# Context chunks loaded straight into the value buffer, and the last keys of head 0 scored from the turned buffer

## The chip, the cores and the metric

The kernel runs as one program on the 8 NeuronCores of a Trainium2 chip. Each core takes 128 of the 1,024 query rows and all 6,404 context rows. No core talks to another. The metric is the device time of the slowest core in microseconds, the median over runs.

## The reference

It is a gated cross-attention block followed by a mixture of experts, on 4 x 256 rows of 256 numbers:

```
q = layernorm(x) @ Wq + bq            # 16 heads of 16
k, v = ctx @ Wkv + bkv                # ctx: 6404 rows of 256
q, k: rounded to 8 bits per row and head; v: rounded to 8 bits per column
p = softmax(q k^T / 4);  p rounded to 0..255
x1 = x + tanh(g) * ((p @ v) @ Wp + bp)
y  = x1 + tanh(g2) * moe(layernorm(x1))   # 64 experts, top 8, and a shared one
```

## The kernel before, in words

**Stage one** goes over the context in 13 chunks of 512 rows, the last of 260. For each chunk SyncE loads it in float32 (`load`). ScalarE copies a high part (`split_high`, `ctx_hi`), VectorE and GpSimd subtract it for the low part, one half of the depth each (`split_low`, `ctx_lo`). TensorE multiplies high and low parts in three products each: keys into `pk` (`project_k`, `pk`), values with the depth on the partitions into `pv` (`project_v`). VectorE quantises the keys (`quantise`): maximum, scale, reciprocal, rounding to `kint`, and back to `kq`. GpSimd splits `kq` into three bfloat16 parts (`split_keys`). TensorE turns the three parts so that the head dimension is on the partitions (`turn_keys`, into `pt`), ScalarE copies them into one of two buffers `turned` (`take_turned`), and two transfers leave from there: ScalarE issues the store to device memory (`store`, 768 KB a chunk), SyncE issues the copies of heads 0 and 1 straight into their key buffers `kT` (`near`). ScalarE also adds the bias to the values and writes them as `vT` (`take_v`), and VectorE takes their maxima.

In the loop of stage one TensorE works on `project_k(c)`, `project_v(c - 1)`, `turn_keys(c - 1)`. `project_k(c)` waits for VectorE's `kint` of chunk c - 1. ScalarE's order is `take_v(c)`, `split_high(c + 3)`, `take_turned(c)`, `store(c)`; `take_turned(c)` waits until store and copies of chunk c - 2 have landed. VectorE's is `quantise(c)`, the maxima, `split_low(c + 2)`. The raw chunk has three buffers (`ctxc`), so `load(c)` waits for both low splits of chunk c - 3, and SyncE issues `load(c)` only after `near(c - 5)`, which waits for the turned chunk.

**The passage**: the values are rounded to 8 bits with their column scales (`rounding`, five pieces on ScalarE and three on GpSimd), TensorE turns them (`turn_values`, 13 turns, spread over the steps of the scores by `VTURNS`), ScalarE keeps them (`keep_values`, seven copies), GpSimd unpacks them into `v`.

**Stage two** goes over 16 heads in pieces of the keys: 772 columns, five times 1,024, and 512. For each TensorE computes the scores (`scores`), VectorE copies them out of PSUM and takes the maximum (line 1121). The step is numbered seven times the head plus the piece. Per head ScalarE takes the exponential (`exp`, line 613), and packed bytes are turned, unpacked by GpSimd and weighed with the values. VectorE may write the scores of head u only when the exponential of head u - 2 is done. ScalarE's order in the passage is the first roundings with `take_turned` of the last chunk between them, three `keep_values`, `exp(0)`, the other `keep_values`, `exp(1)`. The keys of head u from 2 on come from device memory into the key buffer that head u - 2 has left (`load_head`).

**Stage three** is the projection, the router and the experts. The change does not touch it.

Of the kernel before, what the change touches and what calls it, by code (L numbers as in the profile page):

```python
# [22 lines left out]
P = 128  # L23
# [8 lines left out]
RAW = 3  # L32
NEAR = 2
PARTS = 3
# [77 lines left out]
def program(nc, io):  # L112
    with ExitStack() as ctx:
# [11 lines left out]
        def size(specs):  # L125
# [14 lines left out]
            ("qT", [P, H, P], BF16),  # L140
        ])
        def split_specs(a, b):
# [7 lines left out]
              ("qturn", [P, KD, P], BF16), ("qscale", [P, H], F32), ("qinv", [P, H], F32),  # L150
              ("ctxc2", [P, KD, KC], F32)],
             [("v", [P, H, VT, HD], BF16)],
# [7 lines left out]
            ([("ctxc0", [P, KD, KC], F32), ("ctxc1", [P, KD, KC], F32), ("ctx_hi", [P, CTXS, KD, KC], F32R), ("ctx_lo", [P, CTXS, KD, KC], F32R),  # L160
# [3 lines left out]
            ([("vT0", [P, NK], F32)], [("e8", [P, 2, NK], U8), ("words", [P, 2, NC, P], U32)],  # L164
             split_specs(3, 6)),
            ([("vT1", [P, NK], F32)], [("pT", [P, 2, VT, P], BF16)], split_specs(6, SETS)),
# [23 lines left out]
        for stage, specs in zip(stages, banks):  # L190
# [8 lines left out]
        wp, wps, bp, gates, tgates, router, qT = (  # L199
            kept[n] for n in ("wp", "wps", "bp", "gates", "tgates", "router", "qT"))  # L200
# [4 lines left out]
        ctxc = [pre[f"ctxc{n}"] for n in range(RAW)]  # L205
# [4 lines left out]
        vT = [pre["vT0"], pre["vT1"]]  # L210
# [20 lines left out]
        ctx_in = [sem(f"ctx_in{n}") for n in range(RAW)]  # L231
# [43 lines left out]
        VTURNS = [0] * 2 + [1] * NC  # L275
# [23 lines left out]
        def rounding(k, piece):  # L299

            a, w = VPS[piece]
            return vint[:, k, a:a + w], vT[k][:, a:a + w], vinv[:, k:k + 1]
# [32 lines left out]
        def _(sp):  # L335
            def load(c):
                if c >= RAW:
                    sp.wait_ge(lo0_ready, c - RAW + 1)
                    sp.wait_ge(lo1_ready, c - RAW + 1)
                w = width(c)  # L340
                sp.dma_start(ctxc[c % RAW][:, :, 0:w],
                             io["ctx"][c * D * KC:c * D * KC + D * w].rearrange("(p k n) -> p k n", p=P, k=KD)
                             ).then_inc(ctx_in[c % RAW], 16)
# [28 lines left out]
            sp.dma_start(ctxc[0][:, :, 0:D], first[:, :, 0:D]).then_inc(first_in, 16)  # L372
            sp.dma_start(bk, io["bkv"][:, 0:D].broadcast_to([PARTS, D])).then_inc(bk_in, 16)
            sp.dma_start(ctxc[0][:, :, D:KC], first[:, :, D:KC]).then_inc(ctx_in[0], 16)
# [8 lines left out]
            for c in range(RAW, NC):  # L383
                load(c)
                if c >= 4:
                    near(c - 4)
                if c == 8:
                    for dst, src in ((wp[:, :, :], io["Wp"].rearrange("(k p) n -> p k n", p=P)),
                                     (bp[:, :], io["bp"].broadcast_to([P, D])),
                                     (gates[:, 0:1], io["g_xattn"].broadcast_to([P, 1])),  # L390
                                     (gates[:, 1:2], io["g_ffn"].broadcast_to([P, 1])),
                                     (router[:, :, :], io["router"].rearrange("(k p) n -> p k n", p=P))):
                        sp.dma_start(dst, src).then_inc(ffn_in, 16)
                if c == 11:
# [25 lines left out]
        def _(pool):  # L420
# [3 lines left out]
            pool.memset(kT[:, :, :].rearrange("p a n -> p (a n)").bitcast(U32), 0).then_inc(made, 1)  # L424

            def split_low(c):
                pool.wait_ge(hi_ready, c + 1)
                at = slice(0 if c else D, width(c))
                pool.tensor_tensor(ctx_lo[:, c % CTXS, 1, at], ctxc[c % RAW][:, 1, at],  # L429
                                   ctx_hi[:, c % CTXS, 1, at].bitcast(F32), ALU.subtract).then_inc(lo1_ready, 1)  # L430
# [54 lines left out]
            pool.wait_ge(v_rounded_act, 3)  # L485
# [39 lines left out]
        def _(act):  # L525
            def split_high(c):
                act.wait_ge(ctx_in[c % RAW], 16 * (c // RAW + 1))
# [3 lines left out]
                nc.scalar.copy(ctx_hi[:, c % CTXS, :, at], ctxc[c % RAW][:, :, at]).then_inc(hi_ready, 1)  # L531

            def take_v(c):
                act.wait_ge(v_ready, c + 1)
                for k in range(KD):
                    nc.scalar.activation(vT[k][:, c * KC:c * KC + width(c)], v_out(c, k),  # L536
                                         ACT.Identity, bias=bv[:, k:k + 1]).then_inc(v_taken, 1)

            def take_turned(c):
                act.wait_ge(turned_ready, c + 1)  # L540
                if c >= 2:
                    act.wait_ge(stored[c % 2], 16 * (c // 2))
# [13 lines left out]
            nc.scalar.copy(ctx_hi[:, 0, :, 0:D], ctxc[0][:, :, 0:D]).then_inc(hi_first, 1)  # L556
# [10 lines left out]
            for c in range(NC):  # L567
# [27 lines left out]
            for n, (k, piece) in enumerate(((0, 0), (0, 3), (1, 3), (0, 1), (0, 2))):  # L595
# [32 lines left out]
            exp(1)  # L628
            for u in range(2, H - 1):
# [62 lines left out]
        def _(pe):  # L692
# [98 lines left out]
            def turn_values(n):  # L791
# [3 lines left out]
                pe.wait_ge(v_rounded_act, (1, 4, 5, 3)[piece])  # L795
                if piece < 3:
                    pe.wait_ge(v_rounded_pool, piece + 1)
# [12 lines left out]
            def scores(u, c):  # L810
# [56 lines left out]
            for u in range(H):  # L867
                for c in range(NSC):
                    if c == 0 and u >= NEAR:
                        pe.wait_ge(heads_in[u % 2], 16 * (u // 2))  # L870
                    if u == 0:
                        for n in range(-(-SCS[c][0] // KC), -(-sum(SCS[c]) // KC)):
                            pe.wait_ge(near_in[n % 2], 16 * NEAR * (n // 2 + 1))
                    scores(u, c)
# [116 lines left out]
        def _(dve):  # L991
# [7 lines left out]
            def split_low(c):  # L999
                dve.wait_ge(hi_ready, c + 1)  # L1000
                at = slice(0 if c else D, width(c))
                nc.vector.tensor_tensor(ctx_lo[:, c % CTXS, 0, at], ctxc[c % RAW][:, 0, at],  # L1002
# [5 lines left out]
            nc.vector.tensor_tensor(ctx_lo[:, 0, :, 0:D], ctxc[0][:, :, 0:D], ctx_hi[:, 0, :, 0:D].bitcast(F32),  # L1008
# [34 lines left out]
            def quantise(c):  # L1043
# [4 lines left out]
                if c == 8:  # L1048
                    dve.wait_ge(q_taken, 1)
# [17 lines left out]
            def v_maxima(c):  # L1067
                dve.wait_ge(v_taken, KD * (c + 1))
                for k in range(KD):
                    done = nc.vector.tensor_reduce(vm[:, k, c:c + 1], vT[k][:, c * KC:c * KC + width(c)], AX.X, ALU.max,  # L1070
                                                   apply_absolute_value=True)
                done.then_inc(v_max, 1)
# [177 lines left out]
```

## Time and profile before

| what | us |
|---|---|
| median of 3 runs | 314.89 |
| lowest and highest of them | 312.62 and 320.85 |
| the profiled execution's own time | 314.26 |
| span of its slowest core, core 4 | 312.3 |
| busy in that span: TensorE, VectorE, ScalarE, GpSimd | 266.8, 258.6, 212.9, 207.2 |

The span goes from the first to the last instruction of a core; the time of the execution lies 1.96 us above that of the slowest core. The spans of the eight cores go from 301.6 to 312.3 us, so it matters which core a row is from: where nothing else is said, it is core 4.

### The profile page before, as it was taken

The page shows a single profiled execution, that of the slowest core. Times are in us where ns is not written, and L with a number is a line of the kernel's source. Part 1 is how long each engine was busy: PE and PEld are TensorE (multiplying, and loading weights), DVE is VectorE, ACT ScalarE, POOL GpSimd, SP SyncE. Part 2 cuts the span into 40 slices and gives each one's busy share as a digit, 9 for nine tenths or more (in the row PEclk, how much of TensorE's full clock was granted, in tenths as well). Part 3 has the DMA queues.
Part 4 walks back from the last instruction along what each step waited for, and adds up shares of the span by engine and source line. Part 5 has one row for each costly group of instructions (what it writes and reads, how often), then busy time and mean ns, then how long its engine had stood idle before and what let it go on. Part 6 is the DMA issues. An engine that isn't in the chain of part 4 may idle for free.

```text
span 312.3 us, 6211 instructions; the slowest of 8 cores (301.6 to 312.3 us)
## 1 busy us (share of the span) xinstructions
PE 266.8 (85%) x2468; PEld 204.2 (65%) x2468; DVE 258.6 (83%) x453; ACT 212.9 (68%) x228; POOL 207.2 (66%) x145
## 2 busy tenths in 40 slices
PE   1678899899899896377988888888888799999996
PEld 1667788787788784143655555555555598788885
DVE  1699968898797987499999999999999997676631
ACT  3450434714454367689999999999999997876632
POOL 8459574575767549269777888889988893452221
PEclk9999999999999999789799999999999899999999
DMA  6910299999599946644788888854452009980000
GB/s 162 251 66 2 72 169 197 201 195 171 171 164 232 184 87 128 72 82 80 182 179 183 179 182 183 192 94 82 79 92 43 0 8 289 323 318 3 1 0 17
DMA packets 21954, 41.51 MB, mean 133 GB/s; under 512 B 3811, under 2 KB 17798, under 8 KB 21254
## 3 DMA queue, kind: packets, MB, share of 16 engines
q1 hardware_dynamic: 10918, 31.09, 43.0%
q10 hardware_dynamic: 11008, 10.03, 18.0%
q8 instruction: 19, 0.31, 0.4%
q14 instruction: 9, 0.07, 0.1%
HBM read 29.72 MB, written 10.16 MB: 128 GB/s over the span
## 4 chain that ended last, share of the span: by engine, by line
DVE 42%; PE 33%; DMA 12%; ACT 6%; SPq 3%; issue 2%; ACTq 1%; POOL 0%; DVEq 0%; POOLq 0%
DVE s L1121 32%; DMA ctxc<-in_ctx 9%; PE pacc L976 5%; DMA kT<-turned 2%; PE pt L753 2%; PE pgu L87 2%; PE pgu L85 2%; PE pgu L86 2%; PE pk L85 2%; ACT e L613 2%; PE pv L85 2%; ACT turned L545 2%; PE pv L87 2%; DVE kint L1057 2%; PE pv L86 2%
## 5 line engine op out<-in xcount | busy, mean ns | idle before, releaser
L1121 DVE TENSOR_SCALAR_CACHE_REDUCE s<-ps 128x1024 f32<-128x1024 f32 (+2 forms) x112 | 118.2, 1106 | 6.9 <-PE ps L822 6.9
L494 POOL TENSOR_SCALAR pT<-words 128x2048 bf16<-128x2048 uint8 (+1 forms) x56 | 86.8, 1575 | 16.9 <-ACT words L621 16.8
L613 ACT ACTIVATE e<-s,bias,sq 128x6404 uint8<-128x6404 f32 x15 | 85.9, 5725 | 3.2 <-DVE bias L1112 3.1
L822 PE MATMUL ps<-kT,qT 128*128 128x512 bf16 (+1 forms) x208 | 64.7, 388 | 20.9 <-DVE s L1121 11.3
L439 POOL TENSOR_TENSOR kr<-kq 128x1024 f32<-128x1024 f32 (+1 forms) x13 | 24.4, 1874 | 30.8 <-DVE kq L1064 30.7
L822 PEld LDWEIGHTS ps<-kT,qT 128*128 128x128 bf16 x208 | 14.1, 99 | 41.6 <-DVE s L1121 26.8
L536 ACT ACTIVATE vT<-pv,bv 128x512 f32<-128x512 f32 (+1 forms) x25 | 15.6, 675 | 32.4 <-PE pv L87 31.7
L85 PE MATMUL pk<-wkv_hi,ctx_hi 128*128 128x256 f32 x94 | 30.6, 326 | 6.6 <-DVE kint L1057 6.6
L861 PEld LDWEIGHTS po<-v,pT 128*128 128x128 bf16 (+1 forms) x832 | 27.8, 96 | 7.4
L844 PEld LDWEIGHTS pw<-ident,e 128*128 128x128 f32 x184 | 24.4, 150 | 10.5 <-issue 1.6
L844 PE MATMUL pw<-ident,e 128*128 128x128 f32 x184 | 29.5, 289 | 1.3 <-ACT words L621 1.1
L520 POOL TENSOR_TENSOR act_in<-gu,share 128x256 f32<-128x256 f32 (+1 forms) x17 | 12.0, 713 | 26.0 <-DVE gu L1206 25.9
L861 PE MATMUL po<-v,pT 128*128 128x16 bf16 (+1 forms) x832 | 28.2, 169 | 0.0
L442 POOL TENSOR_TENSOR klo<-kr 128x1024 bf16<-128x1024 f32 (+1 forms) x13 | 26.5, 2041 | 1.0
L531 ACT CAST ctx_hi<-ctxc 128x1024 fp32r<-128x1024 f32 (+2 forms) x13 | 12.8, 982 | 20.1 <-DMA ctxc<-in_ctx 20.1
L86 PE MATMUL pk<-wkv_lo,ctx_hi 128*128 128x256 f32 x94 | 26.3, 280 | 0.0
L87 PE MATMUL pk<-wkv_hi,ctx_lo 128*128 128x256 f32 x94 | 26.3, 279 | 0.0
L1162 DVE TENSOR_TENSOR w_lo<-w,w_hi 128x1024 fp32r<-128x1024 f32 x14 | 17.2, 1232 | 7.9 <-ACT w_hi L657 7.8
L85 PEld LDWEIGHTS pk<-wkv_hi,ctx_hi 128*128 128x128 f32 x94 | 18.3, 195 | 7.7 <-issue 7.6
L1002 DVE TENSOR_TENSOR ctx_lo<-ctxc,ctx_hi 128x512 fp32r<-128x512 f32 (+2 forms) x13 | 14.3, 1101 | 10.5 <-ACT ctx_hi L531 10.4
L429 POOL TENSOR_TENSOR ctx_lo<-ctxc,ctx_hi 128x512 fp32r<-128x512 f32 (+2 forms) x13 | 19.1, 1466 | 5.8 <-ACT ctx_hi L531 5.8
L545 ACT COPY turned<-pt 128x1536 uint32<-128x1536 uint32 (+1 forms) x13 | 18.1, 1390 | 6.8 <-PE pt L753 5.2
(190 smaller groups left out, 629.4 us busy)
## 6 DMA issues: line engine op xcount, KB each, us to landing
w<-in_experts SPq DMA_DIRECT2D x16, 768.0 KB, 8.8
kT_parts<-turned ACTq DMA_DIRECT2D x12, 768.0 KB, 10.0
kT<-kT_parts SPq DMA_DIRECT2D x14, 600.4 KB, 7.1
ctxc<-in_ctx SPq DMA_DIRECT2D x11, 512.0 KB, 8.6
kT<-turned SPq DMA_DIRECT2D x24, 48.0 KB, 7.3
wkv<-in_Wkv SPq DMA_DIRECT2D x2, 256.0 KB, 5.5
ctxc<-in_ctx SPq DMA_DIRECT2D x2, 256.0 KB, 4.3
kT_parts<-turned ACTq DMA_DIRECT2D x1, 390.0 KB, 8.1
```

What stands on the lines that cost most here:

```text
L85: nc.tensor.matmul(out, a_hi, b_hi, start=start, stop=False)
L86: nc.tensor.matmul(out, a_hi, b_lo, start=False, stop=False)
L87: return nc.tensor.matmul(out, a_lo, b_hi, start=False, stop=stop)
L439: pool.tensor_tensor(flat(kr1[:, b])[:, 0:n], flat(kq[:, b])[:, 0:n], split_view(kq, b)[:, 0:n], ALU.subtract).then_inc(rest_ready, 1)
L442: pool.tensor_tensor(klo[b][:, :, :].rearrange("p i d -> p (i d)")[:, 0:n], flat(kr1[:, b])[:, 0:n], split_view(kr1, b)[:, 0:n], ALU.subtr ...
L494: nc.gpsimd.tensor_scalar(*unpacking(u % 2, g), 1.0, 0.0, ALU.mult, ALU.add).then_inc(unpacked, 1)
L545: nc.scalar.copy(turned[:, c % 2].bitcast(U32)[:, :, :, 0:w], pt[:, :, :, :].bitcast(U32)[:, :, :, 0:w]).then_inc(turned_taken, 1)
L613: nc.scalar.activation(e8[:, u % 2, :], s[:, u % 2, :], ACT.Exp, bias=bias[:, u % 2:u % 2 + 1], scale=sq[:, u:u + 1], accum_out=sums[:, u: ...
L822: mm = nc.tensor.matmul(ps[:, piece_buffer(u, c), b - a:b - a + m], qT[:, u, :], kT[:, u % 2, b:b + m], start=True, stop=True)
L844: mm = nc.tensor.transpose(out[0:m, (t % 4) * P:(t % 4 + 1) * P], ew[:, t * P:t * P + m], ident[:, :])
L861: mm = nc.tensor.matmul(po[:, u * HD:(u + 1) * HD], pT[0:m, u % 2, t, :], v[0:m, u, t, :], start=(t == 16 * order[0]), stop=(t == min(16 * ...
L1121: nc.vector.tensor_scalar(s[:, j, a:a + w], ps[:, piece_buffer(u, c), 0:w], 1.0, None, ALU.mult, ALU.max, accum_out=smax[:, j, c:c + 1]).t ...
```

## The change

Four things are done.

1. The raw chunks lose their three buffers. Chunk c is loaded into the place in `vT` where its own values will be written later, and `load` has no wait. All 13 loads, and the small weights for later stages, are issued ahead of the first `near`. `vT` becomes one buffer; one instruction takes both maxima of a chunk.
2. The last 260 columns of head 0 are not copied into its key buffer. They are scored from the turned buffer with queries `q0` that are zero outside head 0's 16 rows, in three products, one for each part. `q0` costs a fill on GpSimd and a copy on ScalarE.
3. Head 2 is loaded in three transfers: the first 11 chunks from device memory, chunks 11 and 12 from the turned buffers. The first no longer waits for the stores of the last two chunks.
4. The buffers of stage two change places: `v` and `pT` lie over `vT`, the packed bytes and words over `turned`. So GpSimd waits for the roundings before it unpacks values, and ScalarE waits for stores and copies before it takes the first words. The value turns move to later steps, and the rounding of the last 260 columns of one half goes from ScalarE to GpSimd.

```diff
-RAW = 3
+HELD = 2
+STORES = 1
...
+        vT = pre["vT"]
+
+        def raw(c, at):
+
+            return vT[:, :, c * KC + at.start:c * KC + at.stop]
...
-        VTURNS = [0] * 2 + [1] * NC
+        VTURNS = [0] * 4 + [1] * 4 + [2, 1, 2] + [1] * 4
...
             def load(c):
-                if c >= RAW:
-                    sp.wait_ge(lo0_ready, c - RAW + 1)
-                    sp.wait_ge(lo1_ready, c - RAW + 1)
                 w = width(c)
-                sp.dma_start(ctxc[c % RAW][:, :, 0:w],
+                sp.dma_start(raw(c, slice(0, w)),
...
-                for u in range(NEAR):
+                for u in range(0 if c < NC - 1 else 1, NEAR):
...
-            for c in range(RAW, NC):
+            for c in range(3, NC):
                 load(c)
-                if c >= 4:
-                    near(c - 4)
-                if c == 8:
-                    for dst, src in ((wp[:, :, :], ...
+            for dst, src in ((wp[:, :, :], ...
+                sp.dma_start(dst, src).then_inc(ffn_in, 16)
+            for c in range(NC):
+                near(c)
+                if c == 7:
                     sp.wait_ge(q_stored, 16 * PARTS)
...
-            for c in range(NC - 4, NC):
-                near(c)
             for b in range(2):
-                sp.wait_ge(stored[b], 16 * len(range(b, NC, 2)))
-            for u in range(2, 5):
+                sp.wait_ge(stored[b], STORES * 16 * len(range(b, NC - HELD, 2)))
+            sp.wait_ge(scored, NSC)
+            at = (NC - HELD) * KC
+            sp.dma_start(kT[0:QR, 0, 0:at],
+                         kT_d[0, 2 * HD:3 * HD, :, 0:at].rearrange("d t n -> (d t) n")).then_inc(heads_in[0], 16)
+            for c in range(NC - HELD, NC):
+                sp.dma_start(kT[0:QR, 0, c * KC:c * KC + width(c)],
+                             turned[2 * HD:3 * HD, c % 2, :, 0, 0:width(c)]).then_inc(heads_in[0], 16)
...
+            pool.memset(q0[:, :].bitcast(U32), 0).then_inc(made, 1)
...
-            for piece in range(3):
-                out, values, inverse = rounding(1, piece)
+            for k, piece in ((1, 0), (1, 3), (1, 1), (1, 2)):
+                out, values, inverse = rounding(k, piece)
...
-            for b in range(2):
-                pool.wait_ge(stored[b], 16 * len(range(b, NC, 2)))
-                pool.wait_ge(near_in[b], 16 * NEAR * len(range(b, NC, 2)))
+            pool.wait_ge(v_rounded_act, len(VPS))
...
+                    act.wait_ge(made, 5)
+                    nc.scalar.copy(q0[0:HD, :], pq[0:HD, 0:KC // 8].bitcast(BF16)).then_inc(q_taken, 1)
...
-            for n, (k, piece) in enumerate(((0, 0), (0, 3), (1, 3), (0, 1), (0, 2))):
+            for n, (k, piece) in enumerate(((0, 0), (0, 3), (0, 1), (0, 2))):
...
+            for b in range(2):
+                act.wait_ge(stored[b], STORES * 16 * len(range(b, NC, 2)))
+                act.wait_ge(near_in[b], 16 * (NEAR * len(range(b, NC, 2)) - (b == (NC - 1) % 2)))
...
-                    m = min(KC, a + w - b)
+                    m = min(KC, a + w - b) - (LASTW if n == NSC - 1 else 0)
                     mm = nc.tensor.matmul(ps[:, piece_buffer(u, c), b - a:b - a + m], qT[:, u, :],
                                           kT[:, u % 2, b:b + m], start=True, stop=True)
+                if n == NSC - 1:
+                    pe.wait_ge(turned_taken, NC)
+                    for part in range(PARTS):
+                        mm = nc.tensor.matmul(ps[:, piece_buffer(u, c), w - LASTW:w], q0[:, :],
+                                              turned[:, (NC - 1) % 2, part, 0, 0:LASTW],
+                                              start=(part == 0), stop=(part == PARTS - 1))
...
-                for k in range(KD):
-                    done = nc.vector.tensor_reduce(vm[:, k, c:c + 1], vT[k][:, c * KC:c * KC + width(c)], AX.X, ALU.max,
+                nc.vector.tensor_reduce(vm[:, :, c:c + 1], vT[:, :, c * KC:c * KC + width(c)], AX.X, ALU.max,
```

## Rows read from the trace of the kernel before

**Rows 1.** Span and mean granted TensorE clock of each core.
```profile
core 1: 307.1 us, clock 0.989
...
core 4: 312.3 us, clock 0.978
...
core 7: 305.5 us, clock 0.978
```

**Rows 2.** Who waited for whom: us in total, times, longest.
```profile
ACT ctx_hi L531 <- DMA ctxc<-in_ctx: 20.1, 9, 4.1
...
PE pk L85 <- DVE kint L1057: 6.6, 5, 2.4
```

**Rows 3.** Chain of waits from 55 to 135 us: start, duration, what.
```profile
67.49 12.86 DMA ctxc<-in_ctx
```

**Rows 4.** TensorE in time order: start, duration, operation, idle before and releaser.
```profile
34.51 0.36 PE L85 MATMUL pk<-wkv_hi,ctx_hi 128*128 128x256 f32 x1 [1.39 <-DVE kint L1057]
...
61.02 0.36 PE L85 MATMUL pk<-wkv_hi,ctx_hi 128*128 128x256 f32 x1 [1.26 <-DVE kint L1057]
...
77.19 0.36 PE L85 MATMUL pk<-wkv_hi,ctx_hi 128*128 128x256 f32 x1 [0.76 <-DVE kint L1057]
...
84.88 0.27 PE L753 MATMUL pt<-identb,kq 128*128 128x128 bf16 x2 [1.31 <-ACT turned L545]
...
102.30 0.36 PE L85 MATMUL pk<-wkv_hi,ctx_hi 128*128 128x256 f32 x1 [0.80 <-DVE kint L1057]
```

**Rows 5.** TensorE of core 7 in time order.
```profile
34.50 0.36 PE L85 MATMUL pk<-wkv_hi,ctx_hi 128*128 128x256 f32 x1 [1.12 <-DVE kint L1057]
```

**Rows 6.** ScalarE of core 7 in time order.
```profile
115.71 2.00 ACT L600 ACTIVATE vint<-vT,vinv 128x2048 int8<-128x2048 f32 x1 [0.68 <-ACT turned L545]
...
127.59 5.72 ACT L613 ACTIVATE e<-s,bias,sq 128x6404 uint8<-128x6404 f32 x1
```

**Rows 7.** ScalarE of core 4 in time order.
```profile
47.85 1.44 ACT L545 COPY turned<-pt 128x1536 uint32<-128x1536 uint32 x1
...
120.69 2.00 ACT L600 ACTIVATE vint<-vT,vinv 128x2048 int8<-128x2048 f32 x1 [0.68 <-ACT turned L545]
...
124.06 4.70 ACT L600 ACTIVATE vint<-vT,vinv 128x260 int8<-128x260 f32 x4 [0.68 <-ACT turned L545]
...
133.86 0.59 ACT L606 COPY vwords<-pw 128x512 uint32<-128x512 uint32 x1 [3.31 <-PE pw L805]
134.56 5.72 ACT L613 ACTIVATE e<-s,bias,sq 128x6404 uint8<-128x6404 f32 x1
...
142.42 5.72 ACT L613 ACTIVATE e<-s,bias,sq 128x6404 uint8<-128x6404 f32 x1 [0.34 <-DVE bias L1112]
```

**Rows 8.** TensorE of core 4 in the passage.
```profile
128.48 1.01 PE L822 MATMUL ps<-kT,qT 128*128 128x512 bf16 x2 [3.23 <-DMA kT<-turned]
...
131.72 0.61 PE L822 MATMUL ps<-kT,qT 128*128 128x512 bf16 x1 [1.80 <-DMA kT<-turned]
132.12 0.64 PE L805 MATMUL pw<-ident,vint 128*128 128x128 f32 x2
132.54 0.85 PE L822 MATMUL ps<-kT,qT 128*128 128x512 bf16 x2
```

**Rows 9.** VectorE of core 4 in the passage.
```profile
133.43 0.96 DVE L1121 TENSOR_SCALAR_CACHE_REDUCE s<-ps 128x772 f32<-128x772 f32 x1 [0.17 <-PE ps L822]
```

**Rows 10.** Windows: length, busy us of five engines, PEclk, DMA share, GB/s.
```profile
8.00:16.00 8.00, 5.75 (x27) 5.24 (x28) 5.28 (x10) 3.33 (x4) 3.90 (x3) 1.00 0.92 248
...
24.00:32.00 8.00, 7.03 (x49) 6.00 (x50) 7.79 (x12) 0.27 (x2) 7.84 (x5) 1.00 0.01 2
...
128.00:130.00 2.00, 1.44 (x4) 0.59 (x4) 0.47 (x1) 1.28 (x3) 0.00 (x0) 0.57 0.66 59
```

**Rows 11.** GpSimd at the start, in time order.
```profile
8.75 0.96 POOL L429 TENSOR_TENSOR ctx_lo<-ctxc,ctx_hi 128x256 fp32r<-128x256 f32 x1 [1.40 <-ACT ctx_hi L531]
```

**Rows 12.** DMA issues: kind, count, KB each, median us to landing.
```profile
kT<-kT_parts SPq DMA_DIRECT2D x14, 600.4 KB, 7.1
```

More of the change, by code:

```diff
@@ L198, in program @@
                               "last_sums"))
-        wp, wps, bp, gates, tgates, router, qT = (
-            kept[n] for n in ("wp", "wps", "bp", "gates", "tgates", "router", "qT"))
+        wp, wps, bp, gates, tgates, router, qT, q0 = (
+            kept[n] for n in ("wp", "wps", "bp", "gates", "tgates", "router", "qT", "q0"))
         turned, h, hT, wq, bq, qf, qint, qturn, qscale, qinv = (
@@ L204, in program @@
         bk, bkr, bkl = (early[:, n * D:(n + 1) * D] for n in range(3))
-        ctxc = [pre[f"ctxc{n}"] for n in range(RAW)]
         ctx_hi, ctx_lo, kq, kr1 = (pre[n] for n in ("ctx_hi", "ctx_lo", "kq", "kr1"))
@@ L230, in program @@
             sem(n) for n in ("x_in", "wk_in", "wv_in", "bk_in", "bv_in", "q_in", "ffn_in"))
-        ctx_in = [sem(f"ctx_in{n}") for n in range(RAW)]
+        ctx_in = [sem(f"ctx_in{n}") for n in range(NC)]
         first_in, hi_first, lo_first = sem("first_in"), sem("hi_first"), sem("lo_first")
@@ L371, in _ @@
             first = io["ctx"][0:D * KC].rearrange("(p k n) -> p k n", p=P, k=KD)
-            sp.dma_start(ctxc[0][:, :, 0:D], first[:, :, 0:D]).then_inc(first_in, 16)
+            sp.dma_start(raw(0, slice(0, D)), first[:, :, 0:D]).then_inc(first_in, 16)
             sp.dma_start(bk, io["bkv"][:, 0:D].broadcast_to([PARTS, D])).then_inc(bk_in, 16)
-            sp.dma_start(ctxc[0][:, :, D:KC], first[:, :, D:KC]).then_inc(ctx_in[0], 16)
+            sp.dma_start(raw(0, slice(D, KC)), first[:, :, D:KC]).then_inc(ctx_in[0], 16)
             sp.dma_start(ident[:, :], io["eye"]).then_inc(bk_in, 16)
@@ L382, in _ @@
             sp.dma_start(bq[:, :], io["bq"].broadcast_to([P, D])).then_inc(q_in, 16)
-            for c in range(RAW, NC):
+            for c in range(3, NC):
                 load(c)
-                if c >= 4:
-                    near(c - 4)
-                if c == 8:
[L388 to L394, printed above, removed]
+            for dst, src in ((wp[:, :, :], io["Wp"].rearrange("(k p) n -> p k n", p=P)),
+                             (bp[:, :], io["bp"].broadcast_to([P, D])),
+                             (gates[:, 0:1], io["g_xattn"].broadcast_to([P, 1])),
+                             (gates[:, 1:2], io["g_ffn"].broadcast_to([P, 1])),
+                             (router[:, :, :], io["router"].rearrange("(k p) n -> p k n", p=P))):
+                sp.dma_start(dst, src).then_inc(ffn_in, 16)
+            for c in range(NC):
+                near(c)
+                if c == 7:
                     sp.wait_ge(q_stored, 16 * PARTS)
@@ L397, in _ @@
                     sp.dma_start(qT[0:QR, :, :], qT_d.rearrange("g (h d) t n -> (d t) (g h) n", d=HD)).then_inc(q_loaded, 16)
-            for c in range(NC - 4, NC):
-                near(c)
             for b in range(2):
-                sp.wait_ge(stored[b], 16 * len(range(b, NC, 2)))
-            for u in range(2, 5):
+                sp.wait_ge(stored[b], STORES * 16 * len(range(b, NC - HELD, 2)))
[7 more added lines that the diff above has]
+            for b in range(2):
+                sp.wait_ge(stored[b], STORES * 16 * len(range(b, NC, 2)))
+            for u in range(3, 5):
                 load_head(u)
@@ L530, in split_high @@
                 at = slice(0 if c else D, width(c))
-                nc.scalar.copy(ctx_hi[:, c % CTXS, :, at], ctxc[c % RAW][:, :, at]).then_inc(hi_ready, 1)
+                nc.scalar.copy(ctx_hi[:, c % CTXS, :, at], raw(c, at)).then_inc(hi_ready, 1)
             def take_v(c):
@@ L555, in _ @@
             act.wait_ge(first_in, 16)
-            nc.scalar.copy(ctx_hi[:, 0, :, 0:D], ctxc[0][:, :, 0:D]).then_inc(hi_first, 1)
+            nc.scalar.copy(ctx_hi[:, 0, :, 0:D], raw(0, slice(0, D))).then_inc(hi_first, 1)
             split_high(0)
@@ L628, in _ @@
             exp(1)
+            for b in range(2):
+                act.wait_ge(stored[b], STORES * 16 * len(range(b, NC, 2)))
+                act.wait_ge(near_in[b], 16 * (NEAR * len(range(b, NC, 2)) - (b == (NC - 1) % 2)))
             for u in range(2, H - 1):
@@ L794, in turn_values @@
                 piece = t // 4
-                pe.wait_ge(v_rounded_act, (1, 4, 5, 3)[piece])
-                if piece < 3:
-                    pe.wait_ge(v_rounded_pool, piece + 1)
+                pe.wait_ge(v_rounded_act, (1, 3, 4, 2)[piece])
+                pe.wait_ge(v_rounded_pool, (1, 3, 4, 2)[piece])
                 if n == 0:
@@ L869, in _ @@
                     if c == 0 and u >= NEAR:
-                        pe.wait_ge(heads_in[u % 2], 16 * (u // 2))
+                        pe.wait_ge(heads_in[u % 2], 16 * (u // 2 + (HELD if u % 2 == 0 else 0)))
                     if u == 0:
-                        for n in range(-(-SCS[c][0] // KC), -(-sum(SCS[c]) // KC)):
+                        for n in range(-(-SCS[c][0] // KC), min(-(-sum(SCS[c]) // KC), NC - 1)):
                             pe.wait_ge(near_in[n % 2], 16 * NEAR * (n // 2 + 1))
+                    if u == 1 and c == NSC - 1:
+                        pe.wait_ge(near_in[(NC - 1) % 2], 16 * (NEAR * ((NC - 1) // 2 + 1) - 1))
                     scores(u, c)
```

37 lines of the change are left out of this document (16 added, 21 removed).

## The prediction, written before the changed kernel was run

> **What bounds the kernel now.** Times are of the profiled execution. I read the spans of the cores first, then who waited for whom, then the chain of waits, then the engines in order of time at two places.
>
> The time is that of the slowest core. Core 4 sets it with a span of 312.3 us, while core 7 at the same clock needs 305.5 [rows 1]. ScalarE of core 4 waits 20.1 us in nine places for context chunks, and TensorE waits 6.6 us in five places for VectorE's quantisation [rows 2]. The chain shows why a chunk comes late: SyncE issues it only behind the copy of turned keys of an earlier chunk and five weight loads, and then it needs 12.86 us [rows 3]. The late chunk delays the high split on ScalarE, that delays the low split on VectorE, which stands ahead of the next quantisation, and TensorE cannot overwrite the projected keys until that is done. In the loop over chunks this leaves four holes on TensorE, 1.26, 0.76, 1.31 and 0.80 us, sum 4.13 [rows 4]; the hole of 1.39 ahead of 34.51 belongs to the start and is on core 7 too (1.12), which has no later one [rows 5].
>
> Core 7 is thus the kernel without late chunks. From the fourth chunk's key projection to the first rounding of values it needs 115.71 - 34.50 = 81.21 us [rows 5, 6]; core 4 needs 120.69 - 34.51 = 86.18 [rows 4, 7]. The difference is 4.97 us: the four holes and 0.84 of smaller pieces.
>
> Then comes the passage to the scores. TensorE waits 3.23 us for the copy of chunk 11 and 1.80 for that of chunk 12 [rows 8]. VectorE starts head 1's first piece at 133.43, 0.17 after TensorE gave it free [rows 9]. After that VectorE and ScalarE run in step, with about 7.9 us from the first exponential (134.56) to the second (142.42) [rows 7], and nothing of the change reaches the rest but its starting time.
>
> **The change, part by part.** Loads: ten of them lose the wait for a free buffer and the place behind the copies. SyncE issues them right behind the projection weights of the queries. They are 4.9 MB, and 0.45 MB of weights follow. In 8 to 16 us the queues moved 248 GB/s, in 24 to 32 us they moved 2 [rows 10]. About 4.7 MB are left at 16 us; at 248 GB/s they are in by 35 us, when the loop has only reached its fourth chunk. Every later chunk then waits in SBUF. Each row of 4 KB becomes two of 2 KB at the destination; for that I take no cost up to half the rate (bound below). Gain on core 4: 4.97, between 4.13 (the holes alone) and 6.6 (all quantisation waits). I take 4.97 because the pair of cores measures it directly. The stores of 768 KB a chunk no longer share the queues with loads; no further gain is taken, as core 7 waits for neither.
>
> Small additions: ScalarE copies 16x128 queries into q0 in chunk 6. Its price lies between nothing and the 0.59 of a copy of 128x512 [rows 7], and the cover is the slack that the removed chunk waits leave on ScalarE (20.1 us); without it, it would be 0.6 once. VectorE's wait in chunk 8 for it is long met. GpSimd's fill of q0 stands ahead of its first low split, which begins after 1.40 us of waiting [rows 11]; a fill a hundredth of the keys' buffer fits in. The two maxima in one instruction save at most a start-up each; VectorE is not the limit of the chunks, so nothing. GpSimd takes a value rounding of 260 columns from ScalarE, at most a quarter of a us in ScalarE's 4.70 [rows 7], hidden as shown below.
>
> Passage: the end of head 0 no longer waits for chunk 12's copy (1.80), but for the turned buffer, which ScalarE fills before chunk 11's copy lands, so that wait is gone. Three products of 260 columns replace one. Chunk 11's copy still gates piece 5. Let L be its landing (128.45). The rates of this stretch are 0.40 for a product (131.72 to 132.12) and 0.42 for a value turn (132.12 to 132.54) [rows 8]. From L on: piece 5 0.8, turn 0.4, piece 6 with its three parts 0.8, turn 0.4, piece 7 0.6; VectorE begins head 1 at about L + 3.3, now 133.43 = L + 5.0. That is 1.7 for VectorE. But the value turns are later: the sixth ends behind piece 8, at about L + 5.3, the third keep-copy takes 0.59, and the first exponential starts at L + 5.9, against 134.56 = L + 6.1 now. ScalarE then holds exponential 2 at about L + 13.8 (now 13.97). Head 3's first piece overwrites what exponential 2 reads until 142.42 + 5.72 = 148.14; VectorE comes to it two heads of some 7.7 us after 133.43, at about 148.9. So it has 0.8 of slack there, and keeps about 0.9 of its 1.7. The granted clock was 0.57 in 128 to 130 us [rows 10] after TensorE had stood idle for 3.23; now it stands idle for about 5 before L, so I leave the low level in. Bounds: nothing, if ScalarE's lateness passes on in full; and 4.3, if chunk 11's copy lands early and only ScalarE's own work is left: 120.69 to exponential 1 is 13.87 now, and without waits 3.37 + 4.45 + 3 x 0.59 = 9.6 [rows 7]. I take 0.9, nearest the row of this core; core 7 takes 11.88 for the same stretch [rows 6].
>
> Head 2: one transfer becomes three, issued from about L + 2.3 instead of 4.0, some 0.6 us apart. One of this size takes 7.1 us [rows 12], so all are in at about L + 10.5; the first score of head 2 is due near L + 11. Nothing, at worst 1 us. The wait of GpSimd for stores and copies before it unpacks values goes; its next wait is for the keep-copies, which are ScalarE's. Nothing again.
>
> Sum for core 4: 312.3 - 4.97 - 0.9 = 306.4. Next could be core 1, at 307.1 without late chunks [rows 1]; its passage gains as well, so it ends at 305 to 306. 306.4 and the 1.96 around the span (314.26 - 312.3) give 308.4 us. The profiled 314.26 is 0.6 under the median of 314.89, so the forecast is 0.979 of the median. A measurement of this kernel can tell about 2% from no change, 308.6 to 321.2.
>
> **Rivals.** First, the passage gives nothing: exponential 1, the transfers for head 2 or the low clock eat the 0.9 and up to 1.5 more. For it: exponential 1 hangs on the third keep-copy already (3.31 us of waiting [rows 7]) and its turns move later. Against: all three have some slack. 309 to 311.5.
>
> Second, the end of chunk waits does not show, since another core or the copies and stores that gate the turned buffers set the pace: ScalarE would wait for store and copy of chunk c-2 where it waited for chunk c+3. Against it stands core 7, which has the same stores. 311.5 to 315.
>
> Third, chunk 11's copy lands 2 to 3 us sooner on the slow cores, and the passage gives 3 to 4 on them. Then core 1 is the bound: 303 to 305.
>
> Fourth, slower: the burst is the mechanism. Copies of chunks 0 and 1 are issued on the same queue behind all loads, and ScalarE may write the third turned chunk (at 47.85 now [rows 7]) only when chunk 0's copy is in. TensorE's next turn of keys waits for that write. At 248 GB/s the burst is over at 35 us. It starts to cost when it lasts beyond 47 us, a rate of 4.7 MB in 31 us, 151 GB/s; to end beyond 321.2 it must eat 5.9 + 6.9 = 12.8 us, so last to 60 us: 107 GB/s, with the eight cores loading together. The rows show 248 with eight cores loading at once, and no lower rate where loads alone were under way.
> The Trainium skill (DMA: Bandwidth & Descriptors, Queues, rings and completion order) says that each engine takes the descriptors of one issuing engine's ring in order: the copies cannot overtake the loads. By that rule this rival has the right order of events, and its cost is all a matter of the rate; the chain of this trace, where a chunk waits behind a copy, agrees with the order in the other direction.
>
> **How the numbers follow.** Forecast (both gains, 305 to 309): 0.50. Passage eaten: 0.17. No gain from the chunks: 0.15. Larger passage: 0.08. Slower by over 2%: 0.08. Unnamed, within 2%: 0.02. About 0.37 of the forecast's 0.50 lies under 308.6, so faster by over 2% is 0.37 + 0.08 = 0.45, within 2% 0.47, slower 0.08. The range must leave out no more than 0.2: from 304 to 315 it omits the slower case and the tails of the large gain and of the no-gain case.
>
> **What would show it.** Right: no wait of ScalarE for context on any core; 81 us from the fourth key projection to the first rounding on core 4 too; DMA busy from 8 to 35 us and then only stores and copies; head 1 begins 3 to 3.5 us after chunk 11's copy; first exponential not much earlier than 6 us after it. Wrong: waits for stores or copies ahead of turned copies in 40 to 60 us (the burst), TensorE waiting for head 2's transfers, or the slowest core changed with the sum of the others unmoved.

## The result and the profile after

The changed kernel takes 310.05 us in the median of 20 runs (lowest 307.97), the kernel before 315.08 in 20. The ratio of the two is 0.9853, with a 95% interval of 0.9829 to 0.9877: 1.5% faster, less than the 2% that I had called tellable. The profiled execution took 310.5 us, forecast were 308.4. In some executions of either kernel one die is slower at a lower clock: the medians include them, the ratio does not.

The spans of the cores, with their granted clock, against [rows 1]:

```profile
core 1: 308.5 us, clock 0.972
...
core 4: 307.4 us, clock 0.978
core 5: 308.6 us, clock 0.977
...
core 7: 305.5 us, clock 0.988
```

Core 4 lost 4.9 us of its span, core 7 nothing, and core 1 went from 307.1 up to 308.5. So the change took and gave. Two stretches of each core's trace show where. The first goes from the fourth chunk's key projection to the first rounding of values (stage one), the second from there to the first exponential (the passage):

| core | 0 | 1 | 2 | 3 | 4 | 5 | 6 | 7 |
|---|---|---|---|---|---|---|---|---|
| stage one before | 82.1 | 82.1 | 82.6 | 81.2 | 86.2 | 86.6 | 81.2 | 81.2 |
| stage one after | 81.3 | 81.3 | 81.3 | 81.3 | 81.3 | 81.3 | 81.3 | 81.3 |
| passage before | 11.5 | 11.6 | 11.1 | 10.4 | 13.9 | 14.2 | 11.5 | 11.9 |
| passage after | 12.6 | 15.5 | 13.1 | 13.5 | 13.7 | 15.3 | 13.3 | 14.0 |

**Stage one** is now the same on all cores. The windows of core 5 (length, busy time of TensorE, its weight loads, VectorE, ScalarE, GpSimd, clock, DMA share, GB/s) show the burst, over by about 32 us, at 298 GB/s in the mean of the three windows, where [rows 10] had 248 in the first:

```profile
8.00:16.00 8.00, 6.32 (x41) 5.66 (x40) 5.59 (x8) 2.62 (x3) 2.28 (x3) 1.00 0.98 306
16.00:24.00 8.00, 4.71 (x28) 3.74 (x27) 7.69 (x11) 4.62 (x6) 4.86 (x3) 1.00 1.04 367
24.00:32.00 8.00, 7.64 (x41) 6.95 (x42) 7.82 (x10) 0.00 (x0) 7.84 (x5) 0.79 0.94 221
```

The waits of core 5 answer [rows 2]; those for context that are left are the two of the start:

```profile
ACT ctx_hi L535 <- DMA vT<-in_ctx: 6.2, 2, 4.3
...
PE pk L86 <- DVE kint L1073: 4.5, 2, 3.7
```

**The passage** is longer on seven of eight cores. On core 5, ScalarE in order of time, as [rows 7]:

```profile
116.04 2.00 ACT L606 ACTIVATE vint<-vT,vinv 128x2048 int8<-128x2048 f32 x1 [0.68 <-ACT turned L549]
...
126.88 0.59 ACT L612 COPY vwords<-pw 128x512 uint32<-128x512 uint32 x1 [3.18 <-PE pw L813]
...
131.35 5.73 ACT L619 ACTIVATE e<-s,bias,sq 128x6404 uint8<-128x6404 f32 x1
...
138.75 5.74 ACT L619 ACTIVATE e<-s,bias,sq 128x6404 uint8<-128x6404 f32 x1
```

and TensorE, as [rows 8]:

```profile
125.41 1.01 PE L830 MATMUL ps<-kT,qT 128*128 128x512 bf16 x2 [6.08 <-DMA kT<-turned]
126.22 0.63 PE L813 MATMUL pw<-ident,vint 128*128 128x128 f32 x2
126.64 0.42 PE L830 MATMUL ps<-kT,qT 128*128 128x252 bf16 x1
...
129.85 0.98 PE L813 MATMUL pw<-ident,vint 128*128 128x128 f32 x4
```

Head 0's end no longer waits for chunk 12, the second wait of [rows 8] is gone. But chunk 11's copy, issued right after its turned copy, still gates piece 5 of the scores, which starts 9.4 us after the first rounding, where it was 7.8 on cores 4 and 5. TensorE stands idle for 6.08 us, and it then works at the low level for another 5 us. In the windows of the same core the clock is half the full one until 130 us:

```profile
122.00:124.00 2.00, 0.00 (x0) 0.00 (x0) 0.00 (x0) 1.71 (x1) 0.00 (x0) 0.50 0.98 92
...
126.00:128.00 2.00, 2.00 (x10) 1.46 (x10) 1.49 (x3) 0.59 (x1) 0.37 (x1) 0.50 0.00 0
128.00:130.00 2.00, 2.00 (x8) 1.19 (x7) 1.70 (x6) 0.58 (x1) 1.78 (x3) 0.50 0.46 89
```

"Chunk 11's copy" is in truth two transfers of 48 KB, one for head 0 and one for head 1, and they fare differently. The store and head 0's copy leave in the same moment, 0.65 us ahead of the first rounding; head 1's copy leaves 0.6 us later, behind the store. The transfers issued on core 5 at 115.39 us, with the time from issue to landing last:

```profile
kT_parts<-turned ACTq DMA_DIRECT2D x1, 768.0 KB, 9.8
kT<-turned SPq DMA_DIRECT2D x1, 48.0 KB, 2.6
```

and the one issued at 116.00:

```profile
kT<-turned SPq DMA_DIRECT2D x1, 48.0 KB, 9.3
```

From 116.4 to 119.0 us SyncE's queue (q1) moved the packets of one copy and no more, 64 in number, while the store's queue moved 542:

```profile
q10 hardware_dynamic: 542, 0.56, 80.9%
q1 hardware_dynamic: 64, 0.05, 14.1%
```

Both copies count into one semaphore (`near_in`), and TensorE waits for both before piece 5 of head 0, which reads only the first. On all eight cores head 0's copy is in 1.7 to 2.6 us after the first rounding starts; head 1's needs 7.4 to 9.4 us and lands within 0.4 us of the store. So TensorE waits for a transfer that head 0 does not need. No run gave the two copies semaphores of their own; that it would end the wait with the stores left in place is not shown.

The store itself is slower than before: 7.8 to 9.9 us from issue to landing, 4.9 to 8.6 in the kernel before. The pair of copies was complete there after 4.4 to 7.7 us (mean 6.1), now after 7.4 to 9.4 (mean 8.4).

### The profile page after: what moved, and what is told of

Its sections match the earlier page's. It is cut to its first block, busy times and chain, and to the rows that moved or that the text cites. A ratio compares the mean times of both kernels' runs of the same rounds, so it can differ in the third digit from the quotient of the medians.

```text
span 308.6 us, 6199 instructions; the slowest of 8 cores (303.4 to 308.6 us)
## 1 busy us (share of the span) xinstructions
PE 264.0 (86%) x2471; PEld 202.9 (66%) x2471; DVE 259.3 (84%) x440; ACT 211.8 (69%) x228; POOL 206.7 (67%) x147
## 4 chain that ended last, share of the span: by engine, by line
PE 45%; DVE 42%; DMA 5%; ACT 4%; issue 2%; SPq 1%; POOL 0%; DVEq 0%; POOLq 0%
DVE s L1135 33%; PE pt L762 5%; PE pacc L992 5%; PE pk L86 3%; PE pv L86 3%; PE pv L87 3%; PE pv L88 3%; DMA kT<-turned 3%; PE pk L87 3%; PE pk L88 3%; DMA vT<-in_ctx 2%; PE pgu L86 2%; PE pgu L88 2%; PE pgu L87 2%; ACT e L619 2%
## 5 line engine op out<-in xcount | busy, mean ns | idle before, releaser
L830 PE MATMUL ps<-kT,qT 128*128 128x512 bf16 (+2 forms) x208 | 63.4, 382 | 22.8 <-DVE s L1135 12.5
L86 PE MATMUL pk<-wkv_hi,ctx_hi 128*128 128x256 f32 x94 | 31.3, 333 | 6.2 <-DVE kint L1073 4.5
L858 PEld LDWEIGHTS pw<-ident,e 128*128 128x128 f32 x184 | 22.6, 141 | 11.7 <-issue 2.0
L858 PE MATMUL pw<-ident,e 128*128 128x128 f32 x184 | 27.7, 273 | 2.8 <-ACT vwords L612 1.5
L449 POOL TENSOR_TENSOR klo<-kr 128x1024 bf16<-128x1024 f32 (+1 forms) x13 | 28.0, 2151 | 1.0
L87 PE MATMUL pk<-wkv_lo,ctx_hi 128*128 128x256 f32 x94 | 27.0, 287 | 0.0
L86 PE MATMUL pv<-ctx_hi,wkv_hi 128*128 128x512 f32 (+1 forms) x50 | 20.7, 414 | 0.1
L627 ACT COPY words<-pw 128x512 uint32<-128x512 uint32 x40 | 20.7, 586 | 0.0
L436 POOL TENSOR_TENSOR ctx_lo<-vT,ctx_hi 128x512 fp32r<-128x512 f32 (+2 forms) x13 | 16.7, 1286 | 5.8 <-ACT ctx_hi L535 5.7
```

The source lines that it names most:

```text
L86: nc.tensor.matmul(out, a_hi, b_hi, start=start, stop=False)
L87: nc.tensor.matmul(out, a_hi, b_lo, start=False, stop=False)
L449: pool.tensor_tensor(klo[b][:, :, :].rearrange("p i d -> p (i d)")[:, 0:n], flat(kr1[:, b])[:, 0:n], split_view(kr1, b)[:, 0:n], ALU.subtr ...
L627: nc.scalar.copy(*taking(u, g)).then_inc(packed_taken, 1)
L858: mm = nc.tensor.transpose(out[0:m, (t % 4) * P:(t % 4 + 1) * P], ew[:, t * P:t * P + m], ident[:, :])
```

## The experiments

The question was why the passage grew. Theory A: the stores of chunks 11 and 12 hold chunk 11's copies. Theory B: something in the copies or the new transfers does. Theory C: the later value turns are to blame. "Landing" is the start of head 0's piece 5 on TensorE, counted from the start of the first rounding. It is the landing of the pair only where TensorE waited for it; in runs 1, 5, 6, 11 and 12, and on three cores of runs 8 and 10, the pair was in earlier. "Passage" is as in the table. Runs 1 to 4 and 9 to 12 were made on one chip, 5 to 8 on another. The control, run 9, was made together with runs 10 to 12; beside runs 1 to 4 it is compared across two sessions.

**1. The stores moved behind head 2's transfers.**

```diff
             take_turned(NC - 2)
-            store(NC - 2)
...
                     take_turned(NC - 1)
-                    store(NC - 1)
...
+            for c in range(NC - HELD, NC):
+                sp.wait_ge(turned_taken, c + 1)
+                sp.dma_start(kT_d[...], turned[...]).then_inc(stored[c % 2], 16)
             for b in range(2):
                 sp.wait_ge(stored[b], STORES * 16 * len(range(b, NC, 2)))
```

> The changed kernel with the stores of chunks 11 and 12 issued by SyncE behind the three transfers for head 2, no longer by ScalarE right after the turned copy. Theory A (the copy of chunk 11 lands 9 to 10 us after its turned copy because it shares engines and memory with the stores issued at the same moment): it now lands 2.5 to 4 us after, near 119 us, first exponential 9.6 to 11 us after the first rounding where it is 12.6 to 15.5 now, and the time falls by 3 to 5 us against the changed kernel, to about 306. Theory B (the wait is inside the copy itself or behind something else on its queue): landing and time stay as they are, 310.

Measured: 311.21 us, ratio 0.9861 (0.9813 to 0.9909). Piece 5 starts after 4.41 us on all cores and the passage is 8.8. Yet the time is not lower. VectorE and TensorE of core 5:

```profile
117.85 1.22 DVE L1137 TENSOR_SCALAR_CACHE_REDUCE s<-ps 128x1024 f32<-128x1024 f32 x1
...
119.23 0.59 PE L832 MATMUL ps<-kT,qT 128*128 128x512 bf16 x2 [0.33 <-DMA kT<-turned]
...
143.85 1.68 PE L832 MATMUL ps<-kT,qT 128*128 128x512 bf16 x4 [7.66 <-DMA kT<-kT_parts]
```

Each of the two copies now lands 2.2 us after its issue, so both are in 2.9 us after the first rounding starts. The row names the DMA, but piece 5 waits here for VectorE, which frees its buffer by copying piece 3 until 119.07; that is why the 4.41 is the same on every core. Theory A holds for the landing, B falls. But head 3's load waits for all stores, and these now land late: SyncE issues it at 135.8, and TensorE waits 7.66 us for it. Six us won in the passage are lost between the first and the fourth exponential (29 to 31 us instead of 22.7).

**2. Value turns in their old steps**, `VTURNS = [0] * 2 + [1] * NC`.

> The changed kernel with the value turns in the steps of the kernel before (from step 2 on, one a step). Theory A (the stores hold chunk 11's copy, and only what follows its landing is ordered by the turns): the first keep-copy comes about 1 us sooner after the last rounding and the first exponential 0.5 to 1 us sooner, time 0 to 1 us less than the changed kernel. Theory C (the later turns are what lost the passage): first exponential 11.5 us after the first rounding again on most cores, time 2 to 3 us less, about 307.5.

Measured: 309.47, ratio 0.9818 (0.9773 to 0.9863), against 309.91 of the control (run 9) on the same chip. Passages of 11.1 to 14.6, landings of 7.3 to 10.1. The turns are worth 0.4 us by the medians and 1.5 by the ratios, with intervals that overlap; the copies stay late, so theory C falls as the main cause.

**3. Head 0's end and head 2 as before**, with early loads.

> The changed kernel with head 0's end copied to its key buffer and scored from there, and head 2 loaded whole after all stores, as before; the early loads, the new places of the buffers and the later value turns stay. Theory A: chunk 11's copy still lands 9 to 10 us after its turned copy, so this part of the change did not make it late; chunk 12's copy adds up to 2 us, time 310 to 312. Theory B (the fewer and split transfers made it late): the landing comes back to 5 to 8 us after the turned copy, time 308 to 310.

Measured: 311.49, ratio 0.9884 (0.9834 to 0.9934). The landing stays late (6.1 to 9.9), and chunk 12's copy adds a wait of 0.3 to 2.4. TensorE of core 7, the slowest:

```profile
126.31 1.01 PE L821 MATMUL ps<-kT,qT 128*128 128x512 bf16 x2 [6.57 <-DMA kT<-turned]
...
128.45 0.61 PE L821 MATMUL ps<-kT,qT 128*128 128x512 bf16 x1 [0.70 <-DMA kT<-turned]
```

The new way of heads 0 and 2 is worth about 1.6 us by the medians (311.49 to 309.91) and 0.5 by the ratios, within the intervals, and did not make the landing late.

**4. Loads in their old places on the queue**, without the waits for buffers.

```diff
-            for c in range(3, NC):
-                load(c)
+            load(3)
+            load(4)
+            for c in range(5, NC):
+                near(c - 5)
+                load(c)
```

> The changed kernel with the loads issued in the order of the kernel before, each from chunk 5 on behind the copies of chunk c - 5, but into their new homes and without the wait for a buffer. Theory A with cores in step (early loads bring all cores to the first rounding within 2 us, so their stores meet): ScalarE waits for chunks again on some cores, the first roundings spread over 5 us or more, and the landing of chunk 11's copy varies with it, 5 to 8 us on cores that are early; time 312 to 315. If the free buffers rather than the place on the queue were the cure: no wait for chunks, time 310 as the changed kernel.

Measured: 312.66, ratio 0.9902 (0.9864 to 0.994). ScalarE waits for context again, on core 4:

```profile
ACT ctx_hi L538 <- DMA vT<-in_ctx: 13.9, 9, 3.0
```

Stage one is 83.6 and 83.4 us on cores 4 and 5. Before they were 86.2 and 86.6, in the changed kernel 81.3, so the free buffers alone cure about half of it on these cores and the place on the queue is the other half, by one execution of each. The first roundings spread over 3.1 us, less than expected. Cores 2 and 3 differ most. Core 3 rounds first at 114.92, core 2 at 117.40:

```profile
119.50 0.60 PE L833 MATMUL ps<-kT,qT 128*128 128x512 bf16 x2 [1.28 <-DMA kT<-turned]
```

is core 3 (landing 4.58), and

```profile
125.15 1.01 PE L833 MATMUL ps<-kT,qT 128*128 128x512 bf16 x2 [4.45 <-DMA kT<-turned]
```

is core 2 (7.75). Core 3, ahead of its neighbour, gets its copies early.

**5. Head 3 loaded like head 2**, on top of run 1.

```diff
+            sp.wait_ge(scored, 2 * NSC)
+            sp.dma_start(kT[0:QR, 1, 0:at], kT_d[0, 3 * HD:4 * HD, :, 0:at]...).then_inc(heads_in[1], 16)
+            for c in range(NC - HELD, NC):
+                sp.dma_start(kT[0:QR, 1, ...], turned[3 * HD:4 * HD, c % 2, ...]).then_inc(heads_in[1], 16)
             for b in range(2):
                 sp.wait_ge(stored[b], STORES * 16 * len(range(b, NC, 2)))
-            for u in range(3, 5):
-                load_head(u)
+            load_head(4)
```

> The changed kernel with the stores of chunks 11 and 12 behind head 2's transfers (as in x_late_stores), and head 3 loaded like head 2: 11 chunks from device memory, two from the turned buffers, without a wait for the last stores. Theory A (stores beside the copy of chunk 11 cost the passage, and in x_late_stores the wait only moved to head 3, whose load waited for them): first exponential 8.8 us after the first rounding as there, and 22.7 instead of 29 to 31 us from the first to the fourth exponential; span 300 to 302, time 302 to 305. Theory A2 (the stores' traffic must be paid somewhere, whichever transfer it meets): head 3's first score waits again, 3 us or more, time 306 to 310.

Measured: 307.99, ratio 0.985 (0.9806 to 0.9894). Between both expectations: the passage is 8.8 on every core, head 3 waits 1.6 to 4.2 us. TensorE of core 6:

```profile
139.43 1.68 PE L838 MATMUL ps<-kT,qT 128*128 128x512 bf16 x4 [4.14 <-DMA kT<-turned]
```

The load no longer waits for the stores, but it is under way together with them, which fits theory A2: bytes that leave the copies of chunk 11 alone meet the next transfer.

**6. The same with the loads in their old places.**

> As x_h3, but the context loads are issued in the order of the kernel before, behind the copies of chunk c - 5. It shows what the early loads are worth when the passage is the same on all cores. If the late chunks cost the slowest core what the prediction took from core 4 and 7 (5 us): 4 to 6 us above x_h3. If only the missing buffers cost and not the place on the queue: no difference. x_late_loads lay 2 to 3 above the changed kernel, so 2 to 3 if both effects simply add.

Measured: 308.08, ratio 0.9864 (0.9814 to 0.9914): no difference to run 5. The number of the second expectation holds, its reason does not: stage one of cores 0 and 1 is 83.0 and 83.6 instead of 80.5, so the loads still cost there; but cores 6 and 7 go without any wait at head 3, while in run 5 the fourth exponential comes 24.2 us or more after the first on all eight (22.65 and 23.28 here on cores 6 and 7). Why the medians meet is open: with early loads all cores bring their transfers at once, which fits, and is not shown.

**7. The store of chunk 11 behind the first rounding** in ScalarE's order.

```diff
             take_turned(NC - 2)
-            store(NC - 2)
...
                 if n == 1:
+                    store(NC - 2)
                     take_turned(NC - 1)
```

> The changed kernel with ScalarE issuing the store of chunk 11 only after its first rounding, 2 us after the copies of chunk 11 are issued instead of at the same moment; all else as it is. Theory A in its sharp form (what counts is which of the two is issued first): the copy lands 4.4 to 5 us after the first rounding starts, first exponential at 9 to 10, no new wait at head 3, time 304 to 306. In its blunt form (the completion of the copy still waits behind the bytes of a store issued while it is under way): landing at 6 to 9 as now, time 308 to 310.

Measured: 309.75, ratio 0.9911 (0.9874 to 0.9947). The edit did not do what the expectation says. The store stands behind the rounding, but ScalarE issues it while the rounding still runs, 0.01 us after the first copy. Core 1:

```profile
113.51 2.01 ACT L606 ACTIVATE vint<-vT,vinv 128x2048 int8<-128x2048 f32 x1
113.64 3.17 SPq L351 DMA_DIRECT2D kT<-turned  x3
113.65 0.60 ACTq L554 DMA_DIRECT2D kT_parts<-turned  x1
```

Landings are 5.4 to 8.8. On core 1 and core 4:

```profile
118.88 1.01 PE L830 MATMUL ps<-kT,qT 128*128 128x512 bf16 x2 [1.29 <-DMA kT<-turned]
```

```profile
123.44 1.01 PE L830 MATMUL ps<-kT,qT 128*128 128x512 bf16 x2 [4.58 <-DMA kT<-turned]
```

There was no head start of 2 us, so neither form of theory A is tested here: it is the order of the changed kernel once more, with head 1's copy 0.6 us behind the store.

**8 to 10. TensorE kept busy** (8 and 10; 9 is the changed kernel as it is, the control) with 72 spare products while it waits for chunk 11's copy, added to the changed kernel; the second time beside the control.

```diff
+                    if u == 0 and c == 4:
+                        for _ in range(72):
+                            nc.tensor.matmul(pw[:, 1, 0:P], ones[:, :], ones[:, :], start=True, stop=True)
```

> The changed kernel with 72 spare products of 128x128 on TensorE between head 0's pieces 4 and 5, about 4 us of the 4.2 to 6.2 us in which it stands idle for chunk 11's copy; they add work and wait for nothing. If the low clock after that idle time costs what follows (products at 0.40 instead of 0.21 us): clock 1.0 in the 4 us after the copy's landing, first exponential 1 to 2 us sooner after the landing, time 1 to 1.5 us less than the changed kernel. If the order of turns and keep-copies sets the first exponential at either clock: no difference in time.

> x_awake again, beside the changed kernel on one chip. If the low clock costs what follows the copy's landing: 1 to 2 us less than the control, as the traces of x_awake let expect (first exponential 3.3 to 4.1 us after the landing instead of 4.7 to 6.0). If that is given back before the heads run in step: the same time as the control.

> The changed kernel itself, as control on the chip of the three kernels beside it. 309.5 to 310.5 us; chunk 11's copy lands 7.5 to 9.5 us after the first rounding starts and the first exponential comes at 12.6 to 15.5.

Measured: 308.17 (ratio 0.9862, 0.9818 to 0.9906), and beside the control 307.70 (0.9793, 0.9742 to 0.9844) against its 309.91 (0.9867, 0.9821 to 0.9914): 2.2 us by the medians, though the intervals overlap. The control's landings are 5.9 to 9.3 and its passages 11.9 to 15.2. The mechanism is in the trace. TensorE of core 1 after the spare products, with a landing of 9.81, as late as any:

```profile
117.89 4.18 PE L899 MATMUL pw<-ones 128*128 128x128 bf16 x72
124.56 0.59 PE L830 MATMUL ps<-kT,qT 128*128 128x512 bf16 x2 [2.50 <-DMA kT<-turned]
```

and the clock in a window of the same core (third number from the end):

```profile
124.00:126.00 2.00, 1.44 (x10) 1.02 (x10) 0.80 (x1) 0.58 (x1) 0.00 (x0) 1.00 0.04 7
```

Two products take 0.59 instead of 1.01, and the first exponential comes 4.1 us after the landing (128.66 - 124.56), where core 5 of the changed kernel needs 5.9.

**11. Small stores**, on top of run 5: of chunks 11 and 12 only heads 4 to 15, which alone are read from device memory.

```diff
-                sp.dma_start(kT_d[...], turned[...]).then_inc(stored[c % 2], 16)
+                sp.dma_start(kT_d[1, :, :, ...], turned[:, c % 2, :, 1, ...]).then_inc(stored[c % 2], 16)
+                sp.dma_start(kT_d[0, 4 * HD:P, :, ...], turned[4 * HD:P, c % 2, :, 0, ...]).then_inc(stored[c % 2], 16)
```

> x_h3 with the stores of chunks 11 and 12 cut to heads 4 to 15, the only ones that are read from device memory: 868 instead of 1158 KB. If the bytes of the stores are what holds the transfers behind them: the wait ahead of head 3's first score shrinks from 1.6 to 4.2 us to 0 to 2.5, the fourth exponential comes 22.7 to 25 us after the first (24.2 to 27.3 in x_h3), time 1 to 2 us less than x_h3, so 306 to 307. If it is the number or place of transfers: no change.

Measured: 304.90, ratio 0.9702 (0.9652 to 0.9753), the fastest version. The wait ahead of head 3 is 2.22 us at most; the fourth exponential comes 22.7 to 25.1 us after the first. TensorE of core 7:

```profile
118.95 0.59 PE L840 MATMUL ps<-kT,qT 128*128 128x512 bf16 x2 [0.33 <-DMA kT<-turned]
...
129.09 0.50 PE L840 MATMUL ps<-kT,qT 128*128 128x512 bf16 x2 [0.86 <-DMA kT<-turned]
...
137.76 1.68 PE L840 MATMUL ps<-kT,qT 128*128 128x512 bf16 x4 [1.81 <-DMA kT<-turned]
```

It is 5.0 us under the control. Its range leaves open how much of the last step is the bytes, as run 5 ran on another chip; by the ratios to the kernel before, 0.9702 and 0.985, the intervals do not overlap.

**12. The small stores issued first**, once chunk 11's copies have landed.

> x_h3_small with these stores issued as soon as chunk 11's copies have landed, 3.5 us sooner and ahead of head 2's transfers. If all transfers of the passage share one rate: no wait at head 3, but up to 2 us at head 2, sum smaller, time 304 to 306.5. If heads 2 and 3 both land in time: 303 to 304. If head 2 now waits 3 us or more: 307 or more.

Measured: 307.84, ratio 0.9806 (0.9761 to 0.9851). Head 2 now waits 1.3 to 4.2 us; TensorE of core 6, the slowest:

```profile
133.39 0.83 PE L841 MATMUL ps<-kT,qT 128*128 128x512 bf16 x2 [4.19 <-DMA kT<-turned]
```

Same bytes, other order, 2.9 us more, with intervals that do not overlap: here head 2's transfers had to go first.

## Why the prediction was partly right

**Loads: the mechanism and size were right.** Core 4's stage one is 81.32 us; core 7's 81.21 of [rows 5, 6] was the forecast. The burst rival did not come: chunk 0's copies were in when ScalarE wrote the third turned chunk, at 45.63 on core 5, though only 0.1 us before. The Trainium skill's rule of descriptors in ring order (DMA: Bandwidth & Descriptors, Queues, rings and completion order) did no harm: the last context chunk had landed at 31.7 us on core 5 and 34.1 on core 1, and the first copy was issued at 36.4 and 35.9. No run here had a burst that lasted longer. The chain of [rows 3], which the prediction counts as an agreement with that rule, is none: there the chunk is behind a copy because SyncE waits for the turned chunk before it issues either.

**The passage: the step that failed.** I wrote "Chunk 11's copy still gates piece 5" and put L where core 4 had it, 7.8 us after the first rounding, with only a sooner landing as the other bound. L is a result of the change. It also is not the landing of the copy that head 0 needs, but of head 1's, which goes behind the store. Measured were 7.5 to 9.5 us, and the stretch of 13.87 with a gain of 0.9 became 15.3 and 15.5 on the two slowest cores. From L on the working held on the slow cores: head 1's first piece on VectorE of core 5 starts 3.4 us after piece 5 on TensorE (forecast 3.3), the first exponential 5.9 after (forecast 5.9). What I missed there is that a longer wait makes the low clock last longer: on core 1 it was low from about 127.3 to 130.7 us before and is from about 120.3 to 130.5 now. The medians of runs 9 and 10 price the low clock at about 2 us, with intervals that overlap.

**The slowest core: failed.** I let core 1 end "at 305 to 306" because "its passage gains as well". It lost 3.9 us in the passage, gained 0.7 in stage one (82.05 to 81.32) and 1.4 ahead of it (35.54 to 34.15), and with core 5 it set the time. For core 4 the sum was 306.4, measured 307.4.

**The rival "passage eaten"** gave 309 to 311.5 and holds the result, which the forecast case of 305 to 309 does not. Its named causes were the third keep-copy, head 2 and the clock. TensorE did not wait for head 2, the clock did cost, and the main one, the landing, was not among them: the number came true for a reason that was not foreseen.

That the stores hold the pair of copies is shown (run 1). That they hold it longer after the change because early loads bring the cores into step is only argued. For it: over the 39 landings of five kernels in which stores and copies meet (changed, runs 2, 3, 4, 8) a core lands the sooner the further it is ahead of its neighbour (0 and 1, 2 and 3, and so on), correlation -0.58; the four cores more than 0.9 us ahead land at 4.6 to 6.7, the others at 7.3 to 10.1. The kernel before agrees: its cores 0, 3 and 6, each over 2 us ahead of the neighbour, had both copies after 4.4 to 4.6 us, the other five after 5.6 to 7.7. Against it: each core's time counts from its own first instruction, and the traces do not show that neighbours start together; and no run set the cores apart on purpose.

## What to carry to other kernels

Price a transfer that gates a stage by what else is on the DMA when it is issued, and not by its landing before; a change that evens out the cores may also line up their transfers, which is argued here and not shown. Look at what a semaphore counts: here a wait for two copies held work that needed only the one that had landed 5 us or more earlier. Check in the trace when a transfer is issued: a place behind an operation in the program is not a later issue (run 7). When stores are moved out of the way of a copy, follow the next reader of what they wrote: the wait went from chunk 11's copies to head 3 (7.66 us), and fewer bytes in the right order took most of it out (2.22 us at most in run 11). For the slowest of several cores, sum every core that lies within the expected gain.

## What the runs showed of the hardware

A copy of 48 KB within a core's memory, alone, lands 2.2 us after its issue (run 1, the two copies of chunk 11 on all eight cores). In the changed kernel one issued in the same moment as a store of 768 KB from the other queue lands after 2.4 to 3.2 us, and one issued 0.6 us behind the store after 7.4 to 9.4, within 0.4 us of the store. After 4 to 6 us without a product TensorE's clock was at the lower of its two levels (two products of 512 columns in 1.01 us instead of 0.59). In the changed kernel it stayed there for 5.2 us of work on core 5 and 5.5 on core 1; 72 spare products of 4.18 us in all, followed by 2.5 us of waiting, left it at the upper one (run 10, core 1). ScalarE issued a transfer that stands behind its rounding 0.14 us after the rounding had started and 1.87 before it ended (run 7, core 1).
